# A new order for a step of a fused graph attention and gated update kernel

## The chip, the cores and the metric

The kernel runs on one core of a Trainium2 chip. The metric is the device time of one execution in microseconds (us). Engine names are those of the profile: PE is TensorE, DVE is VectorE, ACT is ScalarE, POOL is GpSimd, and SP is SyncE, which here only issues transfers.

## The reference

Eight graphs of 1024 nodes with 256 features each go through two layers. The first is attention over the graph's edges, with 8 heads of width 32; the second gathers the neighbours' sum and updates each node by gates. In short:

```
q, k, v = x @ Wq + bq, x @ Wk + bk, x @ Wv + bv          # heads of 32
scores  = q k^T / sqrt(32), -inf where adj == 0
h       = softmax(scores) v @ Wo + bo
x1      = layernorm(h + x) * gamma0 + beta0
weight  = (adj == label) / (count of the label in the row + 1e-8)     # labels 1 to 4
out     = relu((weight @ x1, by label) @ Wd.T + bd)
r, z    = sigmoid(out @ Wri.T + x1 @ Wrh.T + b), sigmoid(out @ Wzi.T + x1 @ Wzh.T + b)
n       = tanh(out @ Wni.T + bni + r * (x1 @ Wnh.T + bnh))
result  = layernorm((1 - z) * n + z * x1) * gamma1 + beta1
```

The adjacency entries that the inputs hold are 0 and 1, so only label 1 gathers anything. Both kernels compute the update for label 1 alone and count at the end whether any other entry was seen; a general branch, which does not run here, would then redo it.

## The kernel before, in words

Everything is one program with an instruction list for each engine, written out by hand; semaphores tie the lists together. There is no scheduler: the order of an engine's work is the order of the source, and an instruction that waits holds up all that stand behind it on its engine.

The program makes steps. A step for graph b has two stages.

Stage A (`phase_a`) is the attention of graph b: four quarters (two groups g of four heads, two halves of the queries), each with eight key tiles, so 32 iterations q. In each, PE makes two pairs of score tiles (L415, 128x1024, into the PSUM buffers SP0 and SP1), ACT takes the exponential (L712), DVE masks it by a minimum with the edges (L895), and two iterations later PE multiplies it with the values (L435). Once a quarter PE spreads the reciprocal row sums (L448) and DVE normalises the quarter (L885). In between PE projects graph b+1 to q and k (`project`, L373, at the iterations of `PROJECT_AT`), ACT copies the result out of PSUM with its bias (L688), DVE rounds it to a high part (L854) and POOL subtracts to get the low part (L1108). SP copies the parts into stacks of 96 rows (L279), so that one matmul forms hi*hi + hi*lo + lo*hi.

Stage B (`phase_b`) finishes graph b: the output projection (L508), the addition of x with statistics on DVE (L962 to L971), the norm (DVE L978, POOL L1149 and L1151 for gamma and beta), the split of x1 into three bf16 parts (ACT L773 and L779, POOL L1156 and L1163), edge counts (L524) and their reciprocals turned to rows (L533), the sums over neighbours (L553, 48 matmuls for each half of the nodes), `wd` (L575), and for each of four blocks six gate products (L587) with blends on ACT and DVE. Between these, `score_tiles` makes 64 tiles of 128x1024 for graph b+1, which give every row's maximum and sum: PE (L489), DVE adds the mask and takes the maximum (L926), ACT takes the exponential and the sum (L737). Only two PSUM buffers and two SBUF buffers serve these tiles, so PE, DVE and ACT move in step. The maxima are then turned, written to memory and read back into the stacks (L340, L343) as a row for stage A. `finish` (PE L396, DVE L863 to L874, POOL L1114 to L1128) does the last norm and the store.

A first step only prepares graph 0; a last one only finishes graph 7. The code says how the tiles are placed in stage B:

```
for i in range(4):
    ...                                  # output product i (L508)
    if i > 0:
        score_tiles(1)
        if prepare:
            values(n, i - 1)
```

The functions that the diff touches follow.

## Time and profile before

| | before |
|---|---|
| median of 3 runs | 2145.35 us (2138.22 to 2146.44) |
| the profiled execution | 2146.65 us, span 2144.6 us |
| PE busy | 1843.2 us, 86% of the span |
| DVE busy | 1703.3 us, 79% |
| ACT busy | 1407.5 us, 66% |
| POOL busy | 447.7 us, 21% |
| granted TensorE clock, mean | 0.906 of full speed |
| DMA | 156.65 MB, mean 73 GB/s |

Busy time is the union of an engine's instructions over the whole span. Matmuls overlap and their ends are modelled, so a busy PE is not necessarily at its peak; the distance between the starts of two matmuls says more. The granted clock tells which share of 2.4 GHz TensorE had in a stretch: 0.50 is its lower level of 1.2 GHz, and values between the two are stretches with both. In the rows, `SP<-qst,kst` is a tile of the PSUM buffer SP made from the stacks, `ground` is the large SBUF area that holds probabilities in stage A and the gates in stage B, `turned` holds the attention's output and then the bf16 parts, GB are four PSUM banks. A bracket gives the idle time ahead of an instruction and what ended it. The letters SPq before a line are the transfer queue of SyncE.

### The profile page before, as it was taken

The numbers are of one execution on the slowest core, as the hardware profiler recorded it, in microseconds if no ns is written. First come the engines' busy times: TensorE is split into PE (matmuls) and PEld (weight loads), VectorE is DVE, ScalarE is ACT, GpSimd is POOL, SyncE is SP. The second block draws the span as 40 slices with busy tenths as digits, with TensorE's granted clock in tenths as the row PEclk, the third lists the DMA queues.
The fourth block names the chain that finished last, engine by engine and source line by source line (L and its number), as shares of the span: only waits on it lengthen the run. The fifth ranks groups of instructions, "written<-read, shape, count | busy, mean of one in ns | idle before, by whom it ended". The sixth has DMA issues, their size and how long they took to land. (4 is left out here: it accounts for less than half of the span.)

```text
span 2144.6 us, 23756 instructions
## 1 busy us (share of the span) xinstructions
PE 1843.2 (86%) x8438; PEld 903.8 (42%) x8461; DVE 1703.3 (79%) x2417; ACT 1407.5 (66%) x2069; POOL 447.7 (21%) x262
## 2 busy tenths in 40 slices
PE   4778989899898989989798998989899897989785
PEld 1423355335443345433553344433454335543332
DVE  2787888797887988789887878889887897879713
ACT  1795668675786758766686657867488575867411
POOL 1001130231303221131302313032311313021212
PEclk9658979999899989999899998999899997999998
DMA  6321323123121232113331231212321123300000
GB/s 177 86 98 61 82 86 108 70 66 73 64 83 70 69 79 100 53 65 77 91 108 70 51 87 50 99 70 69 79 99 50 70 62 105 109 31 11 1 20 20
DMA packets 56489, 156.65 MB, mean 73 GB/s; under 512 B 9376, under 2 KB 21536, under 8 KB 56352
## 3 DMA queue, kind: packets, MB, share of 16 engines
q1 hardware_dynamic: 51888, 138.33, 21.9%
q0 software_dynamic: 4480, 16.78, 2.1%
q8 instruction: 67, 1.10, 0.2%
q14 instruction: 54, 0.44, 0.1%
HBM read 87.70 MB, written 17.04 MB: 49 GB/s over the span
## 5 line engine op out<-in xcount | busy, mean ns | idle before, releaser
L737 ACT ACTIVATE scores<-scores,negmax 128x1024 f32<-128x1024 f32 x512 | 586.3, 1146 | 302.4 <-DVE negmax L926 301.8
L926 DVE CUSTOM_DVE_ANT_0 scores<-SP,bias 128x1024 f32<-128x1024 f32 x512 | 613.4, 1221 | 120.8 <-PE SP L489 79.7
L895 DVE TENSOR_TENSOR ground<-ground,edge 128x1024 f32<-128x1024 f32 x512 | 654.9, 1338 | 59.9 <-ACT ground L712 59.5
L712 ACT ACTIVATE ground<-SP 128x1024 f32<-128x1024 f32 x512 | 496.8, 1028 | 218.0 <-PE SP L415 212.9
L489 PE MATMUL SP<-kst,qst 96*128 96x512 f32 x1024 | 481.7, 566 | 93.3 <-DVE negmax L926 87.7
L415 PE MATMUL SP<-qst,kst 97*128 97x512 f32 x1024 | 365.2, 465 | 19.4 <-ACT ground L712 14.0
L435 PE MATMUL GB<-ground,vals 128*32 128x512 f32 x2048 | 286.6, 633 | 52.0 <-DVE ground L895 51.5
L489 PEld LDWEIGHTS SP<-kst,qst 96*128 96x128 f32 x1024 | 209.8, 222 | 276.1 <-DVE negmax L926 183.6
L415 PEld LDWEIGHTS SP<-qst,kst 97*128 97x128 f32 x1024 | 173.6, 195 | 254.8 <-ACT ground L712 193.9
L553 PE MATMUL GB<-edge,turned 128*128 128x512 bf16 x489 | 151.3, 388 | 17.4 <-POOL x1c L1163 9.5
L1114 POOL TENSOR_SCALAR small<-mv 128x4 f32<-128x4 f32 x16 | 12.2, 764 | 715.4 <-DVE mv L866 715.4
L435 PEld LDWEIGHTS GB<-ground,vals 128*32 128x32 f32 x2048 | 41.0, 110 | 158.7 <-DVE ground L895 120.5
L1108 POOL TENSOR_TENSOR scores<-scores 128x512 fp32r<-128x512 f32 x32 | 48.9, 1528 | 269.9 <-DVE scores L854 269.9
L553 PE MATMUL GB<-edge,x1c 128*128 128x512 bf16 x256 | 98.5, 385 | 0.0
L737 ACT ACTIVATION_READ_ACCUMULATOR scores<-scores,negmax 128x1 f32 x512 | 95.9, 187 | 0.0
L575 PE MATMUL GB<-ground,wd 128*128 128x512 f32 x128 | 68.5, 663 | 30.6 <-ACT ground L747 19.5
L1108 POOL TENSOR_TENSOR x1c<-x1c,adj_t 128x512 fp32r<-128x512 f32 x32 | 54.2, 1694 | 151.9 <-DVE adj_t L854 151.9
L1133 POOL TENSOR_TENSOR x<-x,row_bo 128x2048 f32<-128x2048 f32 x8 | 37.9, 4743 | 217.1 <-DMA x<-in_x 217.1
L373 PE MATMUL GB<-xT,w_q 128*128 128x512 f32 x128 | 68.2, 658 | 16.9 <-DMA xT<-in_xT 5.9
L553 PEld LDWEIGHTS GB<-edge,turned 128*128 128x128 bf16 x512 | 40.1, 99 | 80.8 <-issue 45.6
L508 PE MATMUL GB<-w_o,turned 128*128 128x256 f32 x256 | 66.0, 412 | 6.5 <-DVE turned L885 6.5
L373 PE MATMUL GB<-xT,w_k 128*128 128x512 f32 x128 | 65.3, 633 | 3.1 <-ACT x1c L688 1.6
(117 smaller groups left out, 2144.1 us busy)
## 6 DMA issues: line engine op xcount, KB each, us to landing
adj_n<-in_adj SPq DMA_DIRECT2D x64, 512.0 KB, 3.4
qst<-scores SPq DMA_DIRECT2D x192, 128.0 KB, 2.3
kst<-adj_t SPq DMA_DIRECT2D x128, 128.0 KB, 2.4
turned<-in_adjT SPq DMA_DIRECT2D x32, 512.0 KB, 4.8
xT<-in_xT SPq DMA_DIRECT2D x8, 1024.0 KB, 7.6
kst<-x1c SPq DMA_DIRECT2D x64, 128.0 KB, 2.4
adj_t<-in_adjT SPq DMA_DIRECT2D x16, 512.0 KB, 4.2
x1c<-in_adjT SPq DMA_DIRECT2D x16, 512.0 KB, 4.3
```

The lines of the kernel that those rows point to most:

```text
L373: last = pe.matmul(GB[2][:, :], w0["qk"[k]][:, c, g * P:(g + 1) * P], xT[:, c, nh * HALF:(nh + 1) * HALF], start=(c == 0), stop=(c == DC - 1))
L415: last = pe.matmul(SP[p % 2][:, e * HALF:(e + 1) * HALF], kst[g][0:SROW + 1, h, t * P:(t + 1) * P], qst[g][0:SROW + 1, h, nh * HALF:(nh + ...
L435: last = pe.matmul(GB[k % 2][h * HD:(h + 1) * HD, :], vals[:, tw, f:f + HD], probs[w % PSLOTS][:, h, :], start=(tw == 0), stop=(tw == NT - 1))
L489: last = pe.matmul(SP[u % 2][:, mh * HALF:(mh + 1) * HALF], qst[h // GH][0:KROWS, h % GH, t * P:(t + 1) * P], kst[h // GH][0:KROWS, h % GH ...
L508: last = pe.matmul(GB[i % 2][:, t * D:(t + 1) * D], hT[:, c, (2 * i + t) * P:(2 * i + t + 1) * P], w0["o"][:, c, :], start=(c == 0), stop= ...
L553: last = pe.matmul(GB[2 + dh][:, :], part[:, k, dh * P:(dh + 1) * P], edge[:, k, cols], start=(k == 0 and e == 0), stop=(k == NT - 1 and e ...
L575: last = pe.matmul(GB[2 + oh][:, :], wd[:, c, oh * P:(oh + 1) * P], aggT[:, c, mh * HALF:(mh + 1) * HALF], start=(c == 0), stop=(c == DC - 1))
L712: act.activation(probs[q % PSLOTS][:, 2 * hp:2 * hp + 2, :], SP[p % 2][:, :].rearrange("p (h n) -> p h n", h=2), ACT.Exp).then_inc(s["prob ...
L737: act.activation(scores[u % SLOTS][:, :], scores[u % SLOTS][:, :], ACT.Exp, scale=-1.0, bias=negmax[:, h, t:t + 1], accum_out=rowsum[:, h, ...
L895: dve.tensor_tensor(tile, tile, bc(edge[:, t, j % NH * HALF:(j % NH + 1) * HALF], [P, 2, HALF]), ALU.min).then_inc(s["prob_masked"], 1)
L926: dve.tensor_tensor_reduce(out=scores[u % SLOTS][:, :], in0=SP[u % 2][:, :], in1=bias[t % 2][:, :], scale=-1.0, scalar=-NEG_INF, op0=ALU.a ...
L1108: pool.tensor_tensor(lows_r[k][:, cols], lows[k][:, cols], highs_r[k][:, cols].bitcast(F32), ALU.subtract).then_inc(s["lo_made"], 1)
```

## The change

The arithmetic stays that of the reference, and the tiling too. What differs is where things stand and who does them.

- The 64 score tiles of a step are made in blocks of four heads (`BLOCKS`, `ORDER`): the first group's tiles run two row tiles ahead of the second group's. The maxima of the first group are turned and sent off on their own (`turn_shift`, `SHIFT_AT`), before the second group ends. Four mask tiles are kept instead of two.
- The second group's stacks are filled in three pieces (`move_second`).
- Projections: ACT writes the high part from PSUM, already rounded, and DVE forms the low part from PSUM in one operation (`low_part`); DVE's cast and POOL's subtraction go.
- The output product's bias enters as a bf16 matmul of three rows (`bo_rows`), and POOL's addition to x goes. The first norm's gamma and beta are folded into `wd`, the bias of `wd` and ACT's copy of the turned x1; POOL's four multiplications and additions go.
- Counts, half of the reciprocals and two of four output products stand in stage A, as do the first two score tiles (q = 32 and 33).
- The first four token tiles are normalised ahead of the others (`norm(0)`, `norm(1)`), and the neighbour sums (`neighbours`) take the parts in the order in which they are finished. For the second four DVE also makes the first bf16 part.
- In stage B's last blocks up to two score tiles stand behind each product (`more_tiles`).
- The first step waits for 5 loads instead of 17; the others are made later.

The core of the diff:

```diff
-PROJECT_AT = (8, 10, 12, 14, 21, 23, 25, 27)
+PROJECT_AT = (8, 11, 14, 17, 20, 23, 26, 28)
 PSLOTS = 3
+BIAS_SLOTS = 4
...
+BLOCKS = [(0, 0), (1, 0)] + [x for t in range(2, NT) for x in ((t, 0), (t - 2, 1))] + [(NT - 2, 1), (NT - 1, 1)]
+ORDER = [(t, g * GH + h) for t, g in BLOCKS for h in range(GH)]
+LAST_OF = [max(u for u, (_, h) in enumerate(ORDER) if h // GH == g) for g in range(G)]
...
+SHIFT_AT = LAST_OF[0] + 3
...
+                def move_second():
+
+                    if update:
+                        sp.wait_ge(s["st_ps"], up("st_ps", 3 * PAIRS // 4))
+                    move_part(1, 0, slice(0, HALF))
+                    if update:
+                        sp.wait_ge(s["st_ps"], up("st_ps", PAIRS))
+                    move_part(1, 1)
+                    move_part(1, 0, slice(HALF, N))
 
...
+                def attended(i):
+
+                    if not attend:
+                        return
+                    bank = 3 - i % 2
+                    if i == 0:
+                        if not before:
+                            pe.wait_ge(s["bo_in"], 64)
+                        pe.wait_ge(s["att_sb"], up("att_sb", 3))
+                        pe.wait_ge(s["rec_sb"], up("rec_sb", 4))
+                    if i == 1 and prepare:
+                        pe.wait_ge(s["lo_made"], up("lo_made", 8))
+                    if i == 2:
+                        pe.wait_ge(s["att_sb"], up("att_sb", 4))
+                    if i >= 2:
+                        pe.wait_ge(s["y_sum"], up("y_sum", i - 1))
+                    pe.matmul(GB[bank][:, :].rearrange("p (t d) -> p t d", t=2), ones[0:3, :], bc(bo_rows[:, :], [3, 2, D]),
+                              start=True, stop=False)
+                    for t in range(2):
+                        for c in range(DC):
+                            last = pe.matmul(GB[bank][:, t * D:(t + 1) * D], hT[i // 2][:, c, (2 * (i % 2) + t) * P:(2 * (i % 2) + t + 1) * P],
+                                             w0["o"][:, c, :], start=False, stop=(t == 1 and c == DC - 1))
+                    last.then_inc(s["y_ps"], 1)
...
+                        if q == 6:
+                            pe.wait_ge(s["edge_made"], up("edge_made", 0))
+                            pe.wait_ge(s["rec_sb"], up("rec_sb", 1))
+                            for m in range(NT):
+                                for k in range(NT):
+                                    last = pe.matmul(GB[3][:, 2 * m:2 * m + 2], edge[:, k, m * P:(m + 1) * P], ones[:, 0:2],
+                                                     start=(k == 0), stop=(k == NT - 1))
+                            last.then_inc(s["cnt_ps"], 1)
+                        if q == 13:
+                            pe.wait_ge(s["recip_made"], up("recip_made", 1))
+                            pe.wait_ge(s["rec_sb"], up("rec_sb", 2))
+                            turn_counts(0, 3)
...
+                        if q == 30:
+                            attended(0)
+                        if q == 31:
+                            if before and not more_to_come:
+                                pe.wait_ge(s["fin_normed"], up("fin_normed", 4))
+                            attended(1)
...
+                    values(n, 0)
+                    score_tiles(1)
+                    attended(2)
+                    score_tiles(1)
+                    attended(3)
+                    for i in range(1, 4):
+                        values(n, i)
...
+                    if attend:
+                        pe.wait_ge(s["y_sum"], up("y_sum", 4))
+                        pe.wait_ge(s["x1a_made"], up("x1a_made", 1))
+                    for dh in range(DC):
+                        neighbours(0, dh, 0, 0, first=True)
+                    score_tiles(2)
+                    if attend:
+                        pe.wait_ge(s["x1a_late"], up("x1a_late", 4))
+                    for dh in range(DC):
+                        neighbours(0, dh, 1, 0)
...
-                            tiles = int(q < 3)
+                            more_tiles = ((1, 1, 1, 1, 1, 1), (1, 1, 1, 1, 1, 1), (2, 1, 2, 1, 2, 1), (2, 2, 2, 1, 2, 0))[q]
...
+                                act.activation(x1Ts[mh][:, dh, :], GB[2 * mh + dh][:, :], ACT.Identity, bias=beta0[:, dh:dh + 1],
+                                               scale=gamma0[:, dh:dh + 1]).then_inc(s["x1T_sb"], 1)
...
-                def high_part(n, i):
+                def low_part(n, i):
 
                     g, k, nh = i // 4, i // 2 % 2, i % 2
                     cols = slice(nh * HALF, (nh + 1) * HALF)
-                    dve.wait_ge(s["proj_sb"], up("proj_sb", i + 1))
-                    if update and i == 0:
-                        dve.wait_ge(s["exp_made"], up("exp_made", 0))
-                        dve.wait_ge(s["more_read"], up("more_read", 0))
-                    dve.tensor_copy(highs_r[k][:, cols], lows[k][:, cols]).then_inc(s["hi_made"], 1)
+                    bank = 2 if update else 2 + i % 2
+                    dve.wait_ge(s["hi_made"], up("hi_made", i + 1))
+                    dve.scalar_tensor_tensor(stage_lo[g][k][:, cols], GB[bank][:, :], col[("bq", "bk")[k]][:, g:g + 1],
+                                             stage_hi[g][k][:, cols].bitcast(F32), ALU.add, ALU.subtract).then_inc(s["lo_made"], 1)
...
+                def norm(e):
+
+                    if not attend:
+                        return
+                    dve.wait_ge(s["rstd_made"], up("rstd_made", e + 1))
+                    if e == 1:
+                        dve.wait_ge(s["y_ps"], up("y_ps", 4))
+                        for i in range(4):
+                            dve.tensor_scalar(x1a[1][:, i, :], x1[:, 4 + i, :], mv[:, 4 + i, 0:1], rstd[:, 4 + i:5 + i],
+                                              ALU.subtract, ALU.mult).then_inc(s["x1a_late"], 1)
+                    for i in range(4 * e, 4 * e + 4):
+                        if e == 1:
+                            dve.wait_ge(s["x1a_late"], up("x1a_late", i - 3))
+                        dve.tensor_scalar(x1[:, i, :], x1[:, i, :], mv[:, i, 0:1], rstd[:, i:i + 1],
+                                          ALU.subtract, ALU.mult).then_inc(s["normed"], 1)
...
-                            finish_norm(before + 1, (0, 1))
+                        normalise(QUARTERS - 1)
+                    add_x(1)
+                    score_tiles(2)
+                    add_x(2)
+                    add_x(3)
+                    norm(0)
+                    score_tiles(1)
+                    if not update:
+                        for i in range(6, 8):
+                            low_part(n, i)
+                    norm(1)
+                    score_tiles(9)
...
-                    pool.tensor_tensor(x1[:, :, :], x1[:, :, :], bc(row["bo"][:, :], [P, NT, D]), ALU.add).then_inc(s["biased"], 1)
-                        pool.tensor_tensor(x1[:, half, :], x1[:, half, :], bc(row["g0"][:, :], [P, 4, D]), ALU.mult).then_inc(s["scaled"], 1)
-                        pool.tensor_tensor(x1[:, half, :], x1[:, half, :], bc(row["b0"][:, :], [P, 4, D]), ALU.add).then_inc(s["x1_made"], 1)
-                    pool.tensor_tensor(lows_r[k][:, cols], lows[k][:, cols], highs_r[k][:, cols].bitcast(F32),
-                                       ALU.subtract).then_inc(s["lo_made"], 1)
```

How PE's instructions stand at the end of stage A and the start of stage B, in a step with both (SP0 and SP1 are the two score buffers, kst and qst the stacks, `ground,vals` the weighted values, w_o and w_v the output and value products). Before:

```order
L415 MATMUL SP0<-qst1,kst1 128x512 x2
L415 MATMUL SP1<-qst1,kst1 128x512 x2
L435 MATMUL GB1<-ground,vals 32x512 x12
L508 MATMUL GB0<-w_o,turned 128x256 x4
L508 MATMUL GB1<-w_o,turned 128x256 x4
L489 MATMUL SP0<-kst0,qst0 128x512 x2
L387 MATMUL GB2<-w_v,xT 128x256 x4
L508 MATMUL GB0<-w_o,turned 128x256 x4
L489 MATMUL SP1<-kst0,qst0 128x512 x2
L387 MATMUL GB3<-w_v,xT 128x256 x4
L508 MATMUL GB1<-w_o,turned 128x256 x4
```

And now, from the same last pair of stage A on:

```order
L527 MATMUL SP0<-qst1,kst1 128x512 x2
L527 MATMUL SP1<-qst1,kst1 128x512 x2
L551 MATMUL GB1<-ground,vals 32x512 x4
L485 MATMUL GB2<-bo_rows,ones 128x512
L489 MATMUL GB2<-w_o,turned 128x256 x4
L422 MATMUL SP0<-kst0,qst0 128x512 x2
L551 MATMUL GB1<-ground,vals 32x512 x4
L422 MATMUL SP1<-kst0,qst0 128x512 x2
L551 MATMUL GB1<-ground,vals 32x512 x4
L465 MATMUL GB0<-w_v,xT 128x256 x4
L422 MATMUL SP0<-kst0,qst0 128x512 x2
L485 MATMUL GB3<-bo_rows,ones 128x512
```

An output product now stands ahead of the last two weighted values, and the first two score tiles stand between them.

DVE at the same place, from the addition of x to the tiles behind the norm (`ISA scores,negmax` is one score tile's maximum, `ISA negmax` its read-out). Before:

```order
L926 ISA scores1,negmax<-SP1,bias0 128x1024
L926 ISA negmax 128x1
L962 TENSOR_TENSOR x1<-GB1,x1 128x512
L968 BN_STATS stats<-x1 128x6 x2
L971 BN_AGGR mv<-stats 128x2 x2
L926 ISA scores0,negmax<-SP0,bias0 128x1024
L926 ISA negmax 128x1
L926 ISA scores1,negmax<-SP1,bias0 128x1024
L926 ISA negmax 128x1
L978 TENSOR_SCALAR x1<-x1,mv,rstd 128x256 x8
L926 ISA scores0,negmax<-SP0,bias0 128x1024
```

And now:

```order
L1106 TENSOR_TENSOR x1<-GB3,x1 128x512
L1112 BN_STATS stats<-x1 128x6 x2
L1115 BN_AGGR mv<-stats 128x2 x2
L1106 TENSOR_TENSOR x1<-GB2,x1 128x512
L1112 BN_STATS stats<-x1 128x6 x2
L1115 BN_AGGR mv<-stats 128x2 x2
L1130 TENSOR_SCALAR x1<-x1,mv,rstd 128x256 x4
L1182 ISA scores1,negmax<-SP1,bias0 128x1024
L1182 ISA negmax 128x1
L1125 TENSOR_SCALAR turned<-x1,mv,rstd 128x256 x4
L1130 TENSOR_SCALAR x1<-x1,mv,rstd 128x256 x4
```

The eight normalisations in a row have become four, a tile, and eight, of which four write the bf16 part.

PE in the last block of stage B and at the start of the next stage A (w_rh to w_zi are gate products, `ident,shift_r` the turned maxima). Before:

```order
L587 MATMUL GB1<-ground,w_zi 128x512 x2
L632 MATMUL SP0<-ident,shift_r 64x128
L587 MATMUL GB2<-ground,w_rh 128x512 x2
L587 MATMUL GB3<-ground,w_nh 128x512 x2
L587 MATMUL GB2<-ground,w_ri 128x512 x2
L587 MATMUL GB0<-ground,w_ni 128x512 x2
L587 MATMUL GB1<-ground,w_zh 128x512 x2
L587 MATMUL GB1<-ground,w_zi 128x512 x2
L415 MATMUL SP0<-qst0,kst0 128x512 x2
```

And now:

```order
L721 MATMUL GB3<-ground,w_nh 128x512 x2
L422 MATMUL SP0<-kst1,qst1 128x512 x2
L422 MATMUL SP1<-kst1,qst1 128x512 x2
L721 MATMUL GB2<-ground,w_ri 128x512 x2
L422 MATMUL SP0<-kst1,qst1 128x512 x2
L422 MATMUL SP1<-kst1,qst1 128x512 x2
L721 MATMUL GB0<-ground,w_ni 128x512 x2
L422 MATMUL SP0<-kst1,qst1 128x512 x2
L721 MATMUL GB1<-ground,w_zh 128x512 x2
L422 MATMUL SP1<-kst1,qst1 128x512 x2
L422 MATMUL SP0<-kst1,qst1 128x512 x2
L721 MATMUL GB1<-ground,w_zi 128x512 x2
```

Nine of the second group's tiles now stand between the six products that stood alone.

## Rows read from the trace of the kernel before

**Rows 1.** Busy time by stage. Columns: stretch, its length, engines' busy us, clock, DMA share, GB/s.

```profile
165.70:265.90 100.20, 94.47 (x544) 37.25 (x544) 86.72 (x75) 67.63 (x76) 17.14 (x9) 0.92 0.25 68
...
666.60:768.80 102.20, 92.89 (x554) 36.52 (x552) 93.79 (x88) 69.93 (x81) 27.52 (x16) 0.97 0.22 57
768.80:915.90 147.10, 129.85 (x501) 74.26 (x505) 118.71 (x212) 105.50 (x178) 29.29 (x17) 0.92 0.28 90
...
1920.50:2011.40 90.90, 81.30 (x522) 30.85 (x520) 85.59 (x80) 65.85 (x73) 15.27 (x8) 0.92 0.02 7
```

**Rows 2.** PE in order of time, inside stage A. Columns: start, length, instruction.

```profile
740.34 1.99 PE L373 MATMUL GB<-xT,w_q 128*128 128x512 f32 x4
741.76 1.49 PE L415 MATMUL SP<-qst,kst 97*128 97x512 f32 x4
...
746.54 1.98 PE L373 MATMUL GB<-xT,w_k 128*128 128x512 f32 x4
```

**Rows 3.** PE in order of time, in the middle of stage B.

```profile
815.27 0.83 PE L489 MATMUL SP<-kst,qst 96*128 96x512 f32 x2
815.94 0.61 PE L553 MATMUL GB<-edge,turned 128*128 128x512 bf16 x2
...
851.70 1.03 PE L489 MATMUL SP<-kst,qst 96*128 96x512 f32 x2
...
853.88 1.03 PE L489 MATMUL SP<-kst,qst 96*128 96x512 f32 x2
```

**Rows 4.** PE in order of time, at both ends of a stage A.

```profile
674.71 1.94 PE L435 MATMUL GB<-ground,vals 128*32 128x512 f32 x8 [2.36 <-DVE ground L895]
...
767.72 1.07 PE L435 MATMUL GB<-ground,vals 128*32 128x512 f32 x8 [1.20 <-DVE ground L895]
769.60 3.72 PE L508 MATMUL GB<-w_o,turned 128*128 128x256 f32 x16 [0.81 <-DVE turned L885]
```

**Rows 5.** Busy time of stage B in three stretches; columns as in Rows 1.

```profile
768.80:815.00 46.20, 35.17 (x184) 25.68 (x186) 38.58 (x73) 27.27 (x45) 20.20 (x11) 0.78 0.32 83
815.00:905.90 90.90, 84.69 (x293) 44.07 (x294) 75.58 (x133) 74.42 (x128) 7.84 (x6) 0.98 0.23 81
905.90:915.90 10.00, 9.99 (x24) 4.51 (x25) 4.54 (x8) 3.81 (x7) 1.25 (x1) 1.00 0.58 205
```

**Rows 6.** All engines in order of time, around the first norm.

```profile
785.12 6.79 DVE L978 TENSOR_SCALAR x<-x,mv,rstd 128x256 f32<-128x256 f32 x8
...
786.58 2.44 POOL L1149 TENSOR_TENSOR x<-x,row_g 128x1024 f32<-128x1024 f32 x1 [1.59 <-DVE x L978]
...
793.10 2.36 PE L489 MATMUL SP<-kst,qst 96*128 96x512 f32 x4 [6.56 <-DVE negmax L926]
```

**Rows 7.** Stretches of 8 us; columns as in Rows 1, the clock stands third from the end.

```profile
674.00:682.00 8.00, 7.29 (x32) 3.07 (x32) 7.47 (x7) 2.13 (x3) 0.00 (x0) 0.64 0.00 0
...
794.00:802.00 8.00, 7.06 (x49) 3.58 (x49) 7.42 (x14) 6.84 (x13) 2.71 (x2) 0.50 0.19 66
802.00:810.00 8.00, 7.53 (x55) 5.78 (x53) 6.15 (x13) 7.72 (x13) 4.25 (x2) 0.53 0.01 3
```

**Rows 8.** DVE's normalisation, line 978: shortest, median and longest in ns.

```profile
L978 DVE TENSOR_SCALAR x<-x,mv,rstd x64: 400/407/2496, 283.9 to 2029.7; 128x256 f32<-128x256 f32 x64
```

**Rows 9.** The page's costliest groups: count, busy us and mean ns, idle time before.

```profile
L926 DVE CUSTOM_DVE_ANT_0 scores<-SP,bias 128x1024 f32<-128x1024 f32 x512 | 613.4, 1221 | 120.8 <-PE SP L489 79.7
...
L712 ACT ACTIVATE ground<-SP 128x1024 f32<-128x1024 f32 x512 | 496.8, 1028 | 218.0 <-PE SP L415 212.9
```

**Rows 10.** SP's transfer queue in order of time, at the end of stage A.

```profile
763.35 7.49 SPq L279 DMA_DIRECT2D qst<-scores  x12
```

**Rows 11.** PE in order of time, in the first step and at the first stage A.

```profile
58.55 1.19 PE L489 MATMUL SP<-kst,qst 96*128 96x512 f32 x2 [4.66 <-DMA qst<-scores]
...
165.72 2.05 PE L415 MATMUL SP<-qst,kst 97*128 97x512 f32 x4 [5.29 <-DMA qst<-shift_scratch]
```

**Rows 12.** PE in order of time, at the last graph's first neighbour sum.

```profile
2043.67 0.63 PE L553 MATMUL GB<-edge,turned 128*128 128x512 bf16 x1 [9.47 <-POOL x1c L1163]
```

1044 lines of the change are left out of this document (591 added, 453 removed).

## The prediction

> **What bounds the kernel now.** I read busy time by stretch first, since the page's shares (PE 86%, DVE 79%, ACT 66%) are averages over stages with different limits. The first attention stage starts at 165.7 us, the eighth at 1920.5 [rows 1], so a step takes (1920.5 - 165.7) / 7 = 250.7 us. In the step that I use, stage A (attention, 102.2 us) and stage B (finishing one graph while the next one's score tiles are made, 147.1 us) load DVE with 93.8 + 118.7 = 212.5 us, ACT with 175.4 and PE with 222.7 [rows 1]. PE is the fullest, but part of its busy time is spent at a lower clock or with modelled ends. So I priced its work by starts at the full clock.
>
> A projection in stage A takes 1.42 us and two iterations (scores and weighted values of eight heads' tiles) 6.20 - 1.42 = 4.78 us, 2.39 each [rows 2]. 32 iterations are 76.5, 8 projections 11.4, denominators and transposes about 4.5 (estimate from their matmul counts): 92 us of work in 102. In stage B a gate product with the tile beside it takes 2.18 us, a tile amid the bf16 neighbour sums 0.67 [rows 3], and two products of two token tiles each (output or values) 3.72 with the modelled end [rows 4], so about 1.75 apiece. With 0.66 for a tile a product counts 2.18 - 0.66 = 1.52: 28 products 42.6, 64 tiles 42.2, 8 output and value products 14, 96 bf16 matmuls at about 0.22 (512 columns at 2.4 GHz and a gap) 21, small ones 7: 126 us in 147. Of the step's 250.7 us, PE works 218; the other 33 are waits and low clock. That is what can be won, and DVE (212) and ACT (175) stand close beneath, so not all of it.
>
> Where the 33 us lie: stage B by three stretches [rows 5]. The last 10.0 us are pure gate products. The middle 90.9 us carry 46 tiles, 22 products and the sums, 87 us of work: 4 lost. The first 46.2 us, up to the first neighbour sum, hold 18 tiles, 8 products, counts and reciprocals, 18 x 0.66 + 14 + 3.7 = 29.6: 17 lost. There the order of time shows one cause: DVE's eight normalisations take 6.79 us beside POOL's scaling by gamma and beta, PE waits 6.56 us for the tile queued behind them [rows 6], and then the granted clock is 0.50 and 0.53, nearly all of it the 1.2 GHz level, from 794 to 810 [rows 7]. The rest is mainly stage A's start (PE waits 2.36 us for the first masked pair [rows 4] and runs at a mean clock of 0.64 in the 8 us around it [rows 7]) and its end (1.20 and 0.81 us for the last mask and the last normalisation [rows 4]).
>
> **The change part by part**, per step:
>
> 1. Start of stage B. Counts, one half of the reciprocals and two of the four output products now stand in stage A; the first tiles stand beside the last weighted values. The first norm's scale and shift are folded into later operations, so POOL's four large operations go; the sums begin with four token tiles that are normalised first. One of eight normalisations is 0.41 us (median) alone [rows 8], so four take about 1.4 and the second group of eight about 2.6. Behind them wait only the next tiles, and PE has three value products (5.2), a reciprocal turn, a tile and eight sums (1.7) to do meanwhile, about what DVE needs for two additions, the first norm, a tile and the second norm. I keep 3 us of waits: 17 - 3 = 14 won. If that cover fails, the 6.56 us come back.
>    DVE's normalisation rows go from 0.400 to 2.496 us [rows 8]: two of eight are stretched by the length of one POOL operation. The Trainium skill (SBUF — State Buffer, section SBUF: two separate sides) says that DVE and GpSimd take a shared port pair as an exclusive lock and that the loser "fully blocks"; this trace agrees, with 2.50 against 0.41. It speaks against one part of the change: POOL's subtraction for the first four tiles now meets DVE's second norm. By it the second norm is one POOL operation (about 2.1) longer, and if nothing covered it, 7 x 2.1 = 15 us would come on top of my time.
> 2. Stage A carries more: counts 1.8, half the reciprocals 0.9, two output products 3.5, two tiles 1.3. They come out of stage B, so only their waits cost: at iteration 13 PE waits for ACT's copy of the denominators, which stands behind that iteration's two exponentials; bounds 0 and three ACT operations of about 1.03 [rows 9], 3.1; I take half, 1.5. The bias of the output product becomes a bf16 matmul, 4 x 0.22 = 0.9 more.
> 3. Projections: DVE forms the low part from PSUM (8 x about 0.7) in place of a cast (8 x 0.43), and POOL's subtraction goes, whose stretches lengthened DVE's masks. DVE: +2 and about -4. PE leads there, so nothing is counted. The bank is held for one DVE operation longer; projections now stand three iterations apart, which hides it.
> 4. Start of stage A. Its first buffers are released earlier and POOL no longer adds the bias row to x beside DVE's last blend. Today's loss there is 2.36 us of waiting [rows 4] and 0.36 x 8 = 2.9 of low clock [rows 7], 5.3 in all (bounds of the gain 0 and 5.3). Almost half of it is the pipeline's own filling, which stays: 3 won. End of stage A: tiles and value products stand between the last masks: 2 of 2.0 [rows 4], of which I count 1.5.
> 5. The middle. 59 tiles instead of 46 stand from the first neighbour sum on, some beside the last six products, that run alone now. PE's work there is 59 x 0.66 + 28 x 1.52 + 23 = 104.5 us, DVE's tiles alone are 59 x 1.22 = 72 by the row's mean [rows 9] and with its blends, edges and statistics 94 to 98. Close coupling over two buffers costs more: I take 6 lost instead of 4 (bounds 3 and 14, where DVE and PE took turns). In return a product beside a tile is 1.52, not 1.72: 6 x 0.2 = 1.2 won. Net -1.
> 6. Stack copies on SP: the second group's last 24 stand behind the last score pair, as 24 do today; twelve take 7.49 us to issue [rows 10], so they end some 17 us later. The first tile of that group is now the thirteenth, some 23 us after. Behind them on the same queue stand only the loads of adjacency rows, which are due no sooner. Nothing counted; uncovered it would be a wait of one stretch, see below.
>
> Per step 14 - 1.5 - 0.9 + 3 + 1.5 - 1 = 15.1; times seven 106 us.
>
> **Prologue.** The first tile waits until 58.55 us for copies, and the first attention stage starts at 165.72 after 5.29 us for the shift's trip through memory [rows 11]. Five loads instead of 17 precede the projections, which use two banks and need no POOL: some 19 us earlier at the first tile, but the second group's 36 copies and the late weights on the same queue push back the thirteenth tile, which leaves 7. The trip of the first group's shift is now hidden: 5. Together 12 (bounds 4 and 20).
>
> **Last graph.** No tiles cover anything here. PE's first neighbour sum starts at 2043.67, after 9.47 us for POOL [rows 12], 33 us after the last weighted values. In the new order the chain is: last additions +6, first norm +8, copy +9, sums at the low clock from there, second norm and remaining parts while they run; they should be complete some 20 us sooner. With stage A's start and end: 24 (bounds 14 and 30).
>
> Sum: 106 + 12 + 24 = 142. The profiled execution took 2146.65 us (span 2144.6), 1.3 above the runs' median of 2145.35; from it 2146.65 - 142 = 2004.7, from the median 2003. I forecast **2004 us**, about 7% less.
>
> **Rivals.**
> - *The waits come back elsewhere* (0.20). For it: three engines at 208, 175 and 218 us; once the first stretch is dense, ACT and DVE have to take tiles at 2 us each in the middle, and their fixed orders may not match. Against it: the middle loses only 4 of 90.9 us today. Then a step gains 6: 42 + 12 + 20 = 74, 2073 us.
> - *Nearly all waits go* (0.14): a step at 218 + 9 (pipeline filling and coupling), 24 gained: 168 + 14 + 26 = 208, 1939 us. Against it: DVE has 208 of 227 us.
> - *A second cold stretch* (0.05), slower: if stack copies or their source buffers are late, the thirteenth tile stops PE, and all orders behind it, for 6 us or more, and the clock falls as after the 6.56 us of rows 6 and 7. Such a stop costs 6.6 plus half of the 16 us of rows 7, 14.6. If today's stop stays as well, a step loses 14.6 and gains 6: 7 x 8.6 = 60 against 32 from the ends, 2175 us. It decides from a landing 23 us after the last score pair; I expect 17.
> - *The change does not do what it says* (0.06): additions and norms are so late that PE still waits for the first sum. Only the ends and the transitions gain, some 35 us, 2112 us.
>
> The Trainium skill (TensorE: Matmul & The Clock Gate, Part 1) takes the low clock for the default that activity lifts. Rows 7 agree as far as they go, with 0.50 behind the wait of rows 6. By the rule the third rival's stop is no cheaper than I priced it, and a new order with many short waits could bring the same price without one long wait.
>
> **How the numbers follow.** Forecast 0.55 (own range 1965 to 2045), rivals as given. Range for 8 in 10: 1940 to 2080. What a measurement can tell is 0.5%, 11 us, so 2134.6 to 2156. Faster: 0.55 + 0.20 + 0.14 + 0.04 of the last rival = 0.93, less 0.01 for unlisted mishaps: 0.92; same 0.03; slower 0.05.
>
> **What would show it.** Right: starts of stage A some 235 us apart; no PE wait above 3 us before the first neighbour sum, granted clock near 1 there; normalisations of 0.41 us with one or two of 2.5; stage A about 103 us and stage B 132; last neighbour sums complete by some 23 us after the last weighted values. Wrong: a PE wait on stack copies at the thirteenth tile, middle stretches with DVE and PE both under 85% busy, or a stage A well above 105 us.

## The result

The changed kernel takes 2075.87 us (median of 4 runs, 2073.45 to 2079.33) where the kernel before took 2141.78 on the same chip: ratio 0.9697, 95% interval 0.9661 to 0.9732. It is 3% faster, 66 us, where 142 were forecast. Of the profile, first its size, TensorE's busy time and the granted clock in tenths over 40 slices:

```profile
span 2077.8 us, 24065 instructions
PE 1825.3 (88%) x8509; PEld 882.3 (42%) x8509; DVE 1668.7 (80%) x2474; ACT 1404.1 (68%) x2061; POOL 240.7 (12%) x174
PEclk8558999999999999999999999999999999999997
```

The eight attention stages start at 162.7, 403.1, 652.6, 897.8, 1140.1, 1386.5, 1631.6 and 1874.0 us. A step is (1874.0 - 162.7) / 7 = 244.5 us, not 250.7; so 43 us come from the seven steps, 3 from the prologue and 20 from the last graph (203.8 for 224.1). Busy time by stretch (columns as in rows 1): stage A with its last weighted values, the start of stage B up to the first neighbour sum, the middle up to the next attention stage, two stretches of 8 us inside it, and the last graph.

```profile
652.60:759.00 106.40, 100.83 (x648) 43.21 (x647) 92.88 (x101) 72.39 (x87) 10.73 (x7) 0.97 0.31 83
759.00:772.80 13.80, 13.80 (x69) 11.10 (x66) 12.56 (x31) 6.47 (x12) 3.84 (x5) 1.00 0.53 134
772.80:897.80 125.00, 107.62 (x354) 54.05 (x353) 102.08 (x175) 96.02 (x163) 16.04 (x10) 0.97 0.20 68
...
780.40:788.40 8.00, 5.26 (x20) 2.20 (x19) 7.13 (x9) 5.91 (x10) 4.01 (x3) 0.87 0.41 133
...
796.40:804.40 8.00, 7.51 (x35) 3.74 (x34) 6.99 (x12) 6.87 (x11) 0.00 (x0) 1.00 0.22 69
...
1873.96:2077.80 203.84, 167.48 (x878) 75.03 (x877) 123.71 (x169) 87.61 (x105) 36.30 (x26) 0.91 0.06 19
```

The start of stage B, 46.2 us with a clock of 0.78 before [rows 5], is 13.8 us at full clock, TensorE busy throughout. The stretches at 0.50 and 0.53 [rows 7] are gone. The middle, 100.9 us in which 4 were lost [rows 5], is now 125.0 us with TensorE busy for 107.6. It has 13 more score tiles than before, some 9 us at the prediction's 0.66 us a tile; the rest of the increase is loss. TensorE in order of time shows the first neighbour sum at 772.78 behind an unbroken row of work, and then its waits (the bracket ends a line: idle time before it, and who ended it):

```profile
766.24 5.34 PE L465 MATMUL GB<-w_v,xT 128*128 128x256 f32 x24
771.42 1.05 PE L496 MATMUL GB<-ident,counts 128*128 128x128 f32 x8
772.23 0.71 PE L422 MATMUL SP<-kst,qst 96*128 96x512 f32 x2
...
776.88 0.73 PE L422 MATMUL SP<-kst,qst 96*128 96x512 f32 x2 [1.72 <-DVE negmax L1182]
...
785.24 0.73 PE L422 MATMUL SP<-kst,qst 96*128 96x512 f32 x2 [2.74 <-DVE negmax L1182]
...
852.29 1.98 PE L709 MATMUL GB<-ground,wd 128*128 128x512 f32 x4 [2.77 <-ACT ground L915]
...
867.12 0.72 PE L422 MATMUL SP<-kst,qst 96*128 96x512 f32 x2 [1.92 <-DVE negmax L1182]
...
876.36 0.28 PE L435 MATMUL SP<-ident,shift_r 128*32 128x128 f32 x1 [1.22 <-DVE negmax L1182]
```

With a dozen smaller ones the waits in the middle sum to 17 us, none longer than 2.8. Some 13 us of them are for a score tile whose PSUM buffer VectorE has not read yet. VectorE and GpSimd around the first two:

```profile
768.05 1.35 DVE L1130 TENSOR_SCALAR x<-x,mv,rstd 128x256 f32<-128x256 f32 x4
...
770.46 1.38 DVE L1125 TENSOR_SCALAR turned<-x,mv,rstd 128x256 bf16<-128x256 f32 x4
771.75 3.21 DVE L1130 TENSOR_SCALAR x<-x,mv,rstd 128x256 f32<-128x256 f32 x4
...
781.47 2.44 DVE L1175 TENSOR_SCALAR bias<-adj_n 128x1024 bf16<-128x1024 int32 x1
...
771.57 2.27 POOL L1435 TENSOR_TENSOR ground<-x,turned 128x1024 f32<-128x1024 f32 x1 [1.91 <-issue]
775.04 2.52 POOL L1435 TENSOR_TENSOR ground<-x,turned 128x1024 f32<-128x1024 f32 x1 [1.20 <-DVE x L1130]
779.13 4.24 POOL L1441 TENSOR_TENSOR x1c<-ground,turned 128x1024 bf16<-128x1024 f32 x2 [1.57 <-ACT turned L902]
```

Four scalings of one form take 1.35 us alone and 3.21 beside GpSimd's remainder, where the first of them takes 2.24 and the other three 0.40 each. One mask row (0.69 us elsewhere) takes 2.44. Before, the eight scalings with their 6.79 us [rows 6] were the same thing.

### The profile page after: what moved, and what is told of

Its sections match the earlier page's. It is cut to its first block and busy times, and to the rows that moved or that the text cites. A ratio compares the mean times of both kernels' runs of the same rounds, so it can differ in the third digit from the quotient of the medians.

```text
span 2077.8 us, 24065 instructions
## 1 busy us (share of the span) xinstructions
PE 1825.3 (88%) x8509; PEld 882.3 (42%) x8509; DVE 1668.7 (80%) x2474; ACT 1404.1 (68%) x2061; POOL 240.7 (12%) x174
## 5 line engine op out<-in xcount | busy, mean ns | idle before, releaser
L1182 DVE CUSTOM_DVE_ANT_0 scores<-SP,bias 128x1024 f32<-128x1024 f32 x512 | 615.8, 1222 | 149.3 <-PE SP L422 111.8
L1143 DVE TENSOR_TENSOR ground<-ground,edge 128x1024 f32<-128x1024 f32 x512 | 621.4, 1267 | 85.9 <-ACT ground L856 85.5
L422 PE MATMUL SP<-kst,qst 96*128 96x512 f32 x1024 | 446.6, 531 | 128.7 <-DVE negmax L1182 116.3
L527 PE MATMUL SP<-qst,kst 97*128 97x512 f32 x1024 | 366.9, 467 | 15.7 <-ACT ground L856 15.3
L422 PEld LDWEIGHTS SP<-kst,qst 96*128 96x128 f32 x1024 | 193.4, 207 | 329.9 <-DVE negmax L1182 216.4
L613 PE MATMUL GB<-edge,turned 128*128 128x512 bf16 x512 | 128.0, 393 | 3.8 <-ACT turned L971 3.3
L709 PE MATMUL GB<-ground,wd 128*128 128x512 f32 x128 | 63.3, 619 | 20.0 <-ACT ground L915 20.0
L449 PE MATMUL GB<-xT,w_q 128*128 128x512 f32 x128 | 65.9, 642 | 12.7 <-PEq L266 12.3
L613 PEld LDWEIGHTS GB<-edge,turned 128*128 128x128 bf16 x512 | 46.1, 101 | 70.2 <-issue 24.7
L613 PE MATMUL GB<-edge,x1c 128*128 128x512 bf16 x256 | 66.6, 401 | 1.9 <-POOL x1c L1441 1.9
L721 PE MATMUL GB<-ground,w_nh 128*128 128x512 f32 x128 | 60.9, 598 | 6.9 <-ACT ground L929 6.9
L1216 DVE SCALAR_TENSOR_TENSOR ground<-ground 128x512 f32<-128x512 f32 x32 | 24.3, 758 | 52.7 <-ACT ground L946 52.7
L721 PE MATMUL GB<-ground,w_ni 128*128 128x512 f32 x128 | 66.4, 644 | 0.0
```

Of the source, the lines that this page charges most:

```text
L422: last = pe.matmul(SP[r % 2][:, mh * HALF:(mh + 1) * HALF], qst[g][0:KROWS, h % GH, t * P:(t + 1) * P], kst[g][0:KROWS, h % GH, mh * HALF: ...
L449: last = pe.matmul(GB[bank][:, :], w0["qk"[k]][:, c, g * P:(g + 1) * P], xT[:, c, nh * HALF:(nh + 1) * HALF], start=(c == 0), stop=(c == D ...
L527: last = pe.matmul(SP[p % 2][:, e * HALF:(e + 1) * HALF], kst[g][0:SROW + 1, h, t * P:(t + 1) * P], qst[g][0:SROW + 1, h, nh * HALF:(nh + ...
L613: mm = pe.matmul(GB[2 + dh][:, :], part[:, dh * P:(dh + 1) * P], edge[:, 4 * e + k, mh * HALF:(mh + 1) * HALF], start=(first and k == 0), ...
L709: last = pe.matmul(GB[2 + oh][:, :], wd[:, c, oh * P:(oh + 1) * P], aggT[mh][:, c, :], start=(c == 0), stop=(c == DC - 1))
L721: mm = pe.matmul(GB[bank][:, :], w1[w][:, c, o], v[:, c, :], start=(first and c == 0), stop=(last and c == DC - 1))
```

## What the experiments showed

All are edits of the changed kernel unless said. Beside each time stands its ratio to the kernel before, measured along with it; the changed kernel's own is 0.9697. A step is the mean distance of attention stages in the profiled run (244.5 for the changed kernel), and the middle runs from the first neighbour sum to the next attention stage, 123.4 to 129.1 us in the seven steps of the changed kernel, 125.1 on average. Where an edit halves or narrows an operation, its other columns are left out.

### What the middle takes when VectorE is never late

Every score tile's VectorE and ScalarE instruction works on half its columns:

```diff
-dve.tensor_tensor_reduce(out=scores[u % SLOTS][:, :], in0=SP[ring(u) % 2][:, :], ...
+dve.tensor_tensor_reduce(out=scores[u % SLOTS][:, 0:HALF], in0=SP[ring(u) % 2][:, 0:HALF], ...
-act.activation(scores[u % SLOTS][:, :], scores[u % SLOTS][:, :], ACT.Exp, ...
+act.activation(scores[u % SLOTS][:, 0:HALF], scores[u % SLOTS][:, 0:HALF], ACT.Exp, ...
```

> VectorE's and ScalarE's instruction of every score tile work on 512 of its 1024 columns (row maxima are a constant, one reciprocal is a product); TensorE's work, every order and every wait stay. A tile then costs VectorE 0.65 us and not 1.15, ScalarE 0.8 and not 1.3. It asks what the middle of stage B takes when neither of them can be late. Theory 1 (what is lost over TensorE's work is all VectorE's and ScalarE's lateness): the middle falls from 125 to the work of 105 plus a few, a step from 245 to 229, the kernel to about 2076 - 7 x 16 - 14 in the prologue's tiles = 1950 (1930 to 1975). Rival 2 (TensorE's work was undersized; it is simply longer among tiles): the middle stays over 118, kernel over 2020. Rival 5 (TensorE's clock takes the gain back, as the run with two parts suggests): clock under 0.93 and middle 112 or more.

1917.33 us (0.8949), below theory 1's range of 1930 to 1975: the steps gave 19.6 us each and not 16, and the prologue 24.6. The middle took 104.9 to 105.1 us in all seven steps, at full clock:

```profile
705.76:810.68 104.92, 101.04 (x350) 53.75 (x351) 69.38 (x173) 71.47 (x161) 16.63 (x10) 1.00 0.24 81
```

So the prediction's 104.5 us of TensorE work in the middle was right, the 20 us above it are lateness of the others, with the clock that TensorE loses by it (0.97 for 1.00), and rivals 2 and 5 fall. With VectorE's half alone:

```diff
 (VectorE's line as above; ScalarE's exponential stays whole)
```

> As the run with half tiles, but only VectorE's instruction of a tile works on half the columns; ScalarE's exponential stays whole at 1.33 us a tile. Theory 1 in the form that the runs so far leave (VectorE's lateness is the loss, ScalarE's free time is real): nearly all of that run's gain stays, steps of 225 to 228, 1930 (1915 to 1945). Rival 8 (both are needed: ScalarE is late as well once VectorE is not): steps of 232 or more, 1965 or more.

1973.72 us (0.921), step 231.2:

```profile
961.72:1072.03 110.31, 103.02 (x353) 53.44 (x353) 69.26 (x173) 94.85 (x161) 16.86 (x10) 1.00 0.23 77
```

VectorE's tile carries 14.7 of the 20 us; the other 5.4 go only when ScalarE's tile is halved too. The forecast of 225 to 228 a step was too low, and rival 8's 232 nearly right. Less work for ScalarE while VectorE's tile is whole, in another of its operations:

```diff
-act.activation(adj_t[i % 4], adj_t[i % 4], ACT.Square, bias=minus_half[:, :], ...
+act.activation(adj_t[i % 4][:, 0:64], adj_t[i % 4][:, 0:64], ACT.Square, bias=minus_half[:, :], ...
```

> ScalarE's eight looks through the turned mask work on 64 of 1024 columns: 8 x 0.95 = 7.6 us of ScalarE less a step, all of it in the middle; orders and waits stay. Theory 1 (all three engines share the ring): about a quarter comes through, 2 us a step, 2062 (2055 to 2072). Rival 6 (VectorE's amount of work is what counts; ScalarE has 23% of its time free): within 4 us of 2076.

2076.91 us (0.9693): ScalarE's busy time fell by 6 us a graph (1404.1 to 1356.1 us in all, less than the 7.6 expected), and that brings nothing. ScalarE's score tile was not halved alone, so what it costs while VectorE is late is not shown.

### Less work for TensorE, less for VectorE, a third buffer

```diff
-    for dh in range(DC):
-        neighbours(0, dh, 0, 2)
...
-        neighbours(0, dh, 1, 2, last=True)
 (and the same part of the second half's sums)
```

> The third bfloat16 part is left out of both neighbour sums, on the changed kernel (2076 us): 32 matmuls fewer a graph, 9.0 us of TensorE in the middle of a used stage B. Theory 1 (the loss in the middle is coupling: TensorE, VectorE and ScalarE pass tiles in order over two PSUM tiles, and a bundle on one stops the others): part of it comes back as waits, the middle goes from 125 to about 120 us, whole kernel 2076 - 7 x 5 - 9 = 2032 (2020 to 2045). Rival 2 (TensorE's own work is the bound, and the rest is pipeline noise): nearly all of it, 2076 - 8 x 9 = 2004. Rival 3 (VectorE's 102 us are the bound): nothing in the seven steps, 9 us in the last graph, 2067.

2083.34 us (0.9732, interval 0.9689 to 0.9775), no gain at all: the last graph is 6 us shorter, and the steps are 246.6.

```profile
771.14:898.54 127.40, 106.62 (x322) 53.08 (x321) 100.90 (x175) 96.41 (x163) 16.07 (x10) 0.93 0.19 67
```

32 matmuls fewer, and TensorE is as busy as before, at a clock of 0.93 for 0.97. VectorE's 101 us have not changed, so TensorE stood longer (20.8 us for 17.4) and ran slower in between. Rival 3 comes nearest, with nothing gained in the steps; theory 1 had given 5 us a step.

```diff
-dve.scalar_tensor_tensor(nT[:, oh, :], rT[:, oh, :], 1.0, nT[:, oh, :], ...
+dve.scalar_tensor_tensor(nT[:, oh, 0:64], rT[:, oh, 0:64], 1.0, nT[:, oh, 0:64], ...
 (and so join and combine)
```

> The five VectorE operations of a gate quarter (reset, join, three of combine) work on 64 of 512 columns; the instructions, their order and their waits stay. Each falls from 0.69 to some 0.15 us: 20 x 0.54 = 11 us of VectorE a graph. Theory 1 (coupling): these are the short bundles between tiles, so the tile ring is held up less often: 4 us a step, and 6 in the last graph: 2076 - 28 - 6 = 2042 (2030 to 2055). Rival 2 (TensorE bound): 2 us a step at most, 2056 or more. Rival 3 (VectorE bound): one for one, 2076 - 8 x 11 = 1988.

2054.69 us (0.9601). VectorE lost 8 us of work in the middle, and the middle is 4.3 us shorter (119.5 to 121.2 in the seven steps), a step 3.1:

```profile
764.94:884.46 119.52, 105.89 (x353) 53.65 (x353) 93.26 (x175) 95.78 (x163) 16.25 (x10) 0.99 0.21 71
```

This is at the upper end of theory 1's range of 2030 to 2055 and far from rival 3's 1988: VectorE's amount counts in the middle, at about a half.

```diff
-SLOTS = 2
+SLOTS = 3
```

> Three SBUF score tiles instead of two between VectorE and ScalarE (room is made by three bias slots for four and by the use of one gate weight for two products, whose values are then wrong and whose times stay). Theory 1: the tight ring is the one of two PSUM tiles between TensorE and VectorE, which this leaves alone; in the middle VectorE waited for ScalarE's tile 2.4 us only and TensorE 11.5 for VectorE's: 1 to 2 us a step, 2065 (2055 to 2076). Rival 4 (the SBUF ring between VectorE and ScalarE is what stops the tiles): 5 us or more a step, 2040 or less.

2065.53 us (0.9648), in theory 1's range. In the profiled run the first stage A is 8 us earlier and the steps are 244.0, so the buffer helps the prologue, whose tiles do nothing but follow each other, and not the steps.

### Where VectorE stands, and for whom

```diff
 if e == 0:
+    pool.wait_ge(s["normed"], up("normed", NT))
     pool.wait_ge(s["x1a_made"], up("x1a_made", 1))
```

> GpSimd begins the first remainder (x1 less its first bfloat16 part, 2.27 us) only when VectorE has done norm(1), so no long GpSimd operation stands beside VectorE's eight scalings. Theory C (a GpSimd operation on wide tiles slows some of VectorE's: the four scalings took 3.21 us beside one, 1.35 without; a mask row 2.44 us beside one, 0.68 without): norm(1) takes 2.7 and not 4.6 us, TensorE's first wait of 1.72 us in the middle goes, but the parts x1b and x1c come 3 us later, so that the wait only moves: within 7 us of 2076, with L1130 x4 at 1.35 us in norm(1). Rival: the scalings are slow for another reason (bank or buffer), 3.2 us still.

2053.46 us (0.9574): one wait more on GpSimd, 22 us less in all. The groups by line, busy time and mean ns, first of the changed kernel, then of this one:

```profile
L1175 DVE TENSOR_SCALAR bias<-adj_n 128x1024 bf16<-128x1024 int32 x64 | 52.6, 823 | 13.3 <-DMA adj_n<-in_adj 13.3
L1130 DVE TENSOR_SCALAR x<-x,mv,rstd 128x256 f32<-128x256 f32 x64 | 34.6, 602 | 0.0
```

```profile
L1175 DVE TENSOR_SCALAR bias<-adj_n 128x1024 bf16<-128x1024 int32 x64 | 45.2, 706 | 13.4 <-DMA adj_n<-in_adj 13.4
L1130 DVE TENSOR_SCALAR x<-x,mv,rstd 128x256 f32<-128x256 f32 x64 | 21.9, 410 | 0.0
```

VectorE has 7.4 + 12.7 = 20 us back (and 1.8 in L1125), and a step is 241.3 us, 3.2 shorter. I had expected the wait only to move; the mechanism was right and its effect was misjudged. Two steps of this one execution, windows of their middles, show something else:

```profile
1003.02:1123.10 120.08, 105.97 (x354) 53.54 (x353) 98.76 (x173) 96.17 (x163) 17.35 (x10) 0.99 0.21 71
1482.00:1606.60 124.60, 108.98 (x353) 55.06 (x353) 98.84 (x173) 96.63 (x163) 17.38 (x10) 0.96 0.20 68
```

The instructions are the same. TensorE's waits are too, up to the last quarters (1.23 and 1.21, 0.87 and 0.87, 0.99 and 0.99, 2.77 and 2.77 us). Behind the last of these the same four matmuls take 1.98 us in one step and 2.80 in the other, where the granted clock is 1.00 and 0.79 over the next 8 us:

```profile
1077.58 1.98 PE L709 MATMUL GB<-ground,wd 128*128 128x512 f32 x4 [2.77 <-ACT ground L915]
...
1556.60 2.80 PE L709 MATMUL GB<-ground,wd 128*128 128x512 f32 x4 [2.77 <-ACT ground L915]
```

From there the second falls behind. Over the middle that is 4.5 us: 3.0 of them the same work at the lower clock (108.98 us busy for 105.97), 1.5 more waiting.

```diff
-pool.tensor_tensor(rest[:, half, :], x1[:, half, :], x1a[e], ALU.subtract)
+pool.tensor_tensor(rest[:, half, 0:16], x1[:, half, 0:16], x1a[e][:, :, 0:16], ALU.subtract)
 (and so x1c and the last norm's scale and shift)
```

> GpSimd's wide operations (the remainders of x1 and the last norm's scale and shift, six or eight a step) work on 16 of 256 columns, so some values are wrong; all else stays. Theory C in full (VectorE's two-input and scaling operations on SBUF stand until a wide GpSimd operation ends): beyond the norm and one mask row (3.7 us) also one masking in stage A that took 4.7 us beside GpSimd's 2.37 + 3.25 us; VectorE's busy time falls by 8 us a step or more, steps of 236 to 239, 2030 (2020 to 2045). Rival (GpSimd's wait had already taken all there is, 2053): 2050 or more.

2031.21 us (0.9469), in theory C's range; its steps of 239.3 us lie just above the 236 to 239 given, and VectorE's busy time fell by 6 us a graph (1668.7 to 1619.4 us in all), not 8. The masking in stage A went from a mean of 1267 to 1218 ns, and its shortest, median and longest from the first of these lines to the second:

```profile
L1143 DVE TENSOR_TENSOR ground<-ground,edge x512: 1173/1220/3415, 165.1 to 1962.7; 128x1024 f32<-128x1024 f32 x171
...
L1143 DVE TENSOR_TENSOR ground<-ground,edge x512: 1174/1218/1227, 163.8 to 1923.1; 128x1024 f32<-128x1024 f32 x171
...
L1143 DVE TENSOR_TENSOR ground<-ground,edge 128x1024 f32<-128x1024 f32 x512 | 596.7, 1218 | 98.4 <-ACT ground L856 97.7
```

That is 25 us more of VectorE that stood beside GpSimd: 14 of the changed kernel's 512 maskings took over 1.4 us, and each of them overlapped GpSimd's last scale or shift. Of the 45 us, 9 are the last graph's (194.5 us for 203.8), whose last scale and shift are narrow. GpSimd's remainders also come sooner in this run, which was not separated; TensorE had waited for them 1.9 us in the whole changed kernel. Was the cost in the kernel before as well? Its own GpSimd, with the same wait ahead of its first gamma product:

```diff
 (kernel before)
-pool.wait_ge(s["normed"], up("normed", 4 * (e + 1)))
+pool.wait_ge(s["normed"], up("normed", NT))
```

> The kernel before with one wait: GpSimd begins to scale the first half of x1 by gamma only when VectorE has normalised all eight row blocks. There the eight scalings took 6.79 us, of which 5 stood after GpSimd's operation of 2.44 us had begun. If this cost the kernel before what it costs the changed one (22 us): 2120. Expected instead: VectorE is done 3 us sooner, but in the stretch in which TensorE waits for the parts of x1 anyway, and GpSimd's own chain to them starts 1.5 us later: 2141, within 12 us, rather slower.

2138.71 us, ratio 0.9984 (0.9963 to 1.0006): nothing. The groups by line, then VectorE and TensorE in order of time:

```profile
L919 DVE TENSOR_SCALAR bias<-adj_n 128x1024 bf16<-128x1024 int32 x64 | 59.2, 925 | 0.0
L978 DVE TENSOR_SCALAR x<-x,mv,rstd 128x256 f32<-128x256 f32 x64 | 21.3, 406 | 2.1 <-POOL rstd L1145 2.1
...
789.22 2.90 DVE L919 TENSOR_SCALAR bias<-adj_n 128x1024 bf16<-128x1024 int32 x1
...
785.56 0.98 PE L489 MATMUL SP<-kst,qst 96*128 96x512 f32 x2 [2.48 <-DVE negmax L926]
...
793.44 2.36 PE L489 MATMUL SP<-kst,qst 96*128 96x512 f32 x4 [2.86 <-DVE negmax L926]
```

The scalings fell from 54.3 us to 21.3, but the mask rows rose from 43.7 to 59.2, because GpSimd now met them, and VectorE's whole busy time fell by 11.5 us only (1703.3 to 1691.8). TensorE's wait of 6.56 us [rows 6] became two, of 2.48 and 2.86, and the middle of a step took 102.7 us for 100.9. So moving GpSimd gained nothing there; what taking its cost away altogether would gain was not tested.

### The order of the tiles

In the neighbour sums and beside the last twelve products TensorE does its tiles one by one, where they stood in pairs:

```diff
 for dh in range(DC):
     neighbours(0, dh, 1, 0)
-score_tiles(2)
+    score_tiles(1)
...
-more_tiles = (..., (2, 1, 2, 1, 2, 1), (2, 2, 2, 1, 2, 0))[q]
+more_tiles = (..., (1, 1, 1, 1, 1, 1), (1, 1, 1, 1, 1, 0))[q]
+inner_tiles = ((), (), ("rh", "ri", "zh"), ("rh", "nh", "ri", "zh"))[q]   # a tile between the two matmuls
```

> TensorE's order alone is changed, on the changed kernel: wherever it could, a pair of score tiles in the neighbour sums and beside the last twelve products is put one by one between groups of 4 (neighbours) or 2 (products) matmuls, as the kernel before had them in its neighbour sums. Counts, other engines' orders and waits stay. A tile costs TensorE 0.86 us and VectorE 1.15, so the second of a pair waits for VectorE (0.41 us, many times) if VectorE was not ahead. Theory 1: these small waits go and the bundles are bridged a little: 3 to 4 us a step of 245, 2050 (2040 to 2062). Rival 6 (VectorE has as much to do as TensorE there, in whatever order TensorE gives it): within 7 us of 2076.

2060.41 us (0.9611), 15 us less, at the upper end of theory 1's range, though a step of 242.3 is 2.1 us shorter and not 3 to 4. VectorE's waits for TensorE are down from 112 to 85 us over the kernel. Next, VectorE's own bundles broken up:

```diff
-norm(1)
-score_tiles(9)
+norm(1, 0)
+score_tiles(1)
+norm(1, 1)
+score_tiles(8)
 (and so the finished rows' statistics and scaling)
```

> VectorE's bundles are broken up by tiles: one tile between the two halves of norm(1), one between the two banks of the finished rows' statistics, one between the halves of their scaling. No operation is added or removed. Theory 1: the waits of 1.72, 2.74 and 1.92 us at 776.88, 785.24 and 867.12 in the middle shrink by half, 3 us a step: 2076 - 21 = 2055 (2045 to 2066). Rival 6 (what stops the ring in the middle is that VectorE has as much to do as TensorE in the last quarters, wherever its operations stand): within 7 us of 2076.

2081.42 us (0.9716): nothing, as rival 6 had it. Then the transposes, and the resets:

```diff
 if q == 2:
     turn_shift(0)
+if update and q == 1:
+    pe.wait_ge(s["s_made"], up("s_made", 2))
+    turn_x1(1)
...
-    if q == 1:
-        pe.wait_ge(s["s_made"], up("s_made", 2))
-        turn_x1(1)
 (one tile of this quarter moved ahead of it; ScalarE's copies ahead of its update gate)
```

> The second half's transposes of x1 go ahead of the second quarter's last product and its tile instead of behind them, and ScalarE's two copies of them ahead of the update gate. Theory 1: TensorE's wait of 2.77 us for ScalarE (the matmuls of Wd at 852.29) goes, and about 2 of it stay gained: 2 us a step, 2062 (2055 to 2070). Rival 6: the tiles behind it wait for VectorE instead, within 4 us of 2076.

2068.8 us (0.9651), in the range of theory 1; the wait of 2.77 is 0.94, and a step 0.9 shorter.

```diff
 score_tiles(2)
-reset(2)
 edges(6)
-score_tiles(2)
+score_tiles(1)
+reset(2)
+score_tiles(1)
 (and reset(3) one tile later)
```

> VectorE does reset(2) and reset(3) one tile later. In the changed kernel it stood 2.44 and 2.07 us before them for ScalarE's reset gate with tiles waiting behind. Theory 1: VectorE does the tile in that time, TensorE's waits of 1.22, 0.75 and 0.78 behind them shrink: 2 to 3 us a step, 2058 (2050 to 2068). Rival 7 (the tile is not there either, because TensorE gives it only behind the product that the reset needs): nothing, within 4 us of 2076.

2072.08 us (0.9663, interval 0.9624 to 0.9703), within rival 7's 4 us and not to be told from the changed kernel. VectorE's waits moved: 2.24 us for TensorE's tile in place of 2.44 for ScalarE's gate. The clock moved as well. Two of the seven middles:

```profile
521.20:642.60 121.40, 106.91 (x350) 54.03 (x350) 102.49 (x178) 95.98 (x163) 14.98 (x9) 0.97 0.21 70
761.60:887.60 126.00, 110.01 (x349) 55.92 (x351) 102.96 (x175) 96.14 (x163) 15.75 (x10) 0.95 0.20 67
```

Two took 121.4 us at 0.97, which is 3.7 less than the changed kernel's mean, and five 126.0 at 0.95, with the same instructions.

### The prologue

```diff
+else:
+    load_adj(0, 2)
 move_part(1, 0, slice(0, HALF))
...
 move_part(1, 1)
+if not update:
+    load_adj(0, 3)
```

> In the prologue alone the mask rows of blocks 2 and 3 are loaded ahead of and between the second group's 36 copies, not behind them. In the changed kernel VectorE waited 13.3 us for those rows (block 2, the ninth tile). Theory P (the queue's order cost the prologue its gain): tiles 9 to 12 go at 60 us, the thirteenth when the last copy lands at about 72, where it now starts at about 81: first stage A 8 us earlier (5 to 10), kernel 2068. Rival Q (the copies bound the thirteenth tile anyway and the tiles behind it run at a pace that gives nothing back): within 2 us of 2076.

In the changed kernel VectorE waited for the third block's mask rows, whose load stood behind the second group's 36 copies on the queue (VectorE, then SyncE's queue, in order of time):

```profile
73.01 0.69 DVE L1175 TENSOR_SCALAR bias<-adj_n 128x1024 bf16<-128x1024 int32 x1 [13.29 <-DMA adj_n<-in_adj]
...
68.74 0.59 SPq L287 DMA_DIRECT2D qst<-final  x1
69.38 1.08 SPq L303 DMA_DIRECT2D adj_n<-in_adj  x2
```

With the edit the thirteenth tile is what waits, as theory P said, and the first attention stage is at 153.6 for 162.7:

```profile
69.15 2.08 PE L427 MATMUL SP<-kst,qst 96*128 96x512 f32 x4 [7.54 <-DMA qst<-final]
```

The profiled run had a span of 2066.7, but the five timed runs lie between 2068.53 and 2081.3, median 2080.15 (0.9723). So 9 us in the prologue are shown in the trace, and the kernel's time alone does not show them.

### Together

Single tiles, sooner transposes and first loads:

```diff
 (the edits of "The order of the tiles" but the resets and the bundles, and the prologue's)
```

> The single tiles, the sooner transposes and the first loads of the prologue together. By the parts: 9 us (prologue, as its run's first stage A showed), 7 (transposes: 2069 against 2076), and what single tiles give (0 or 25): 2060 if rival 6 holds, 2035 if theory 1 does.

2052.4 us (0.9576), between the two. With the 15 us that the single tiles gave alone the parts add up to 2045, so 7 us of them are not there. With GpSimd's wait added:

```diff
+    pool.wait_ge(s["normed"], up("normed", NT))
```

> Single tiles, sooner transposes, first loads of the prologue, and GpSimd's wait for norm(1), together. The run without GpSimd's wait gave 2052, GpSimd's wait alone took 22 us off. If the causes are separate (theory 1 and theory C side by side): 2030 (2022 to 2036). If both runs took the same slack (rival 9): 2045 or more.

2029.5 us (0.9466), the sum of the parts, and steps of 238.9 or 239.0 us six times over. With the resets a tile later:

```diff
 (as above: reset(2) and reset(3) one tile later)
```

> The same with reset(2) and reset(3) a tile later on VectorE. With single tiles TensorE gives the third product's tiles sooner; alone the later resets gave 4 us (2072 against 2076), so 2026 against 2030 if they add, and within 2 us of the run without them if not.

2006.64 us (0.9362, interval 0.9332 to 0.9391): 23 us more, where alone the same edit gave 4, within the noise. It is the fastest version, 6.4% below the kernel before and 69 us below the changed one. Its middle, and GpSimd's remainders in it:

```profile
742.33:858.25 115.92, 104.30 (x354) 52.15 (x353) 100.53 (x173) 96.06 (x163) 17.35 (x10) 1.00 0.21 73
```

```profile
742.82 4.57 POOL L1448 TENSOR_TENSOR ground<-x,turned 128x1024 f32<-128x1024 f32 x2 [3.62 <-DVE x L1141]
```

Six of its seven middles are at full clock. They take 115.9 us, of which 104.9 are the floor. Last, the bundles split in this version:

```diff
 (the split of norm(1) and of the finished rows' operations, as above)
```

> The best version so far (2007 us) with norm(1), the finished rows' statistics and their scaling each split by a tile on VectorE. Alone on the changed kernel this did nothing (2081 against 2076). If bundles count once GpSimd's wide operations are out of their way (theory 1): 2 us a step, 1993 (1985 to 2001). Otherwise (VectorE is late by its amount of work between two tiles, 1.15 us a tile and 1 us of gates, and not by single bundles): within 4 us of 2007.

2049.53 us (0.9557), 43 us slower, which no theory had. The order of time shows one reason:

```profile
755.41:876.85 121.44, 107.72 (x354) 53.24 (x353) 101.21 (x174) 96.63 (x163) 16.97 (x10) 0.97 0.20 70
```

```profile
758.36 4.23 POOL L1458 TENSOR_TENSOR ground<-x,turned 128x1024 f32<-128x1024 f32 x2 [6.08 <-DVE x L1144]
...
762.86 1.23 DVE L1196 CUSTOM_DVE_ANT_0 scores<-SP,bias 128x1024 f32<-128x1024 f32 x1 [2.35 <-ACT scores L896]
```

GpSimd waits for the last scaling, which is now behind a tile. It starts 123.8 us after its step begins, not 120.0; 1.3 us of that were lost ahead of the first neighbour sum. ScalarE stands for the remainder, VectorE 2.35 us for ScalarE, and TensorE (1.47 and 0.79 us) for VectorE; the clock of the middle is 0.97 again. Of the middle's 5.5 us, 3.4 are more busy time of TensorE at that clock and 2.1 more idle time. That is a chain the trace shows; that it accounts for all of them was not tested.

## Why the prediction was off, step by step

- **Start of stage B (step 1): right.** The first sum starts 14.8 us after the last weighted values begin, without a wait, and the clock is 1.00. Stage A and the start of B take 244.5 - 125.1 = 119.4 us of a step; the prediction's step of 235.6 less its middle of 110.5 left 125.1 for them, so they came out 5.7 better.
- **The price of GpSimd beside VectorE: named and left out of the sum.** The prediction put it at 15 us by the Trainium skill (SBUF — State Buffer, section SBUF: two separate sides) "if nothing covered it". Little covered it: the wait that takes most of it away is worth 22, 3.2 a step. The trace agrees with the rule in more than the norm. The Trainium skill (SBUF — State Buffer, section Who interferes with whom) says that a VectorE operation with two inputs in SBUF contends with a GpSimd operation that reads SBUF, and that one with at most one such input does not, unless it runs in a mode that uses both port pairs. This case agrees on the first two: the masking, with two inputs in SBUF, had a mean of 1267 ns, and 1218 with GpSimd narrow, while the score tile, with one of its two inputs in PSUM, has 1222 and 1221. In which mode the scalings and mask rows ran, which have one tile in SBUF and did stand, no run here shows.
- **Stage A (steps 2 to 4): about right.** 106.4 us, with the first tiles in it. The 103 that the prediction names does not follow from its own terms: 102.2 and 7.5 of work moved in, 1.5 and 0.9 more, 3 and 1.5 less, are 107.6.
- **The middle (step 5): the step that failed.** The work was right, 104.5 against 104.92 measured with the others out of the way. The coupling was not: "6 lost instead of 4", measured 20 (bounds 3 and 14), of which VectorE's score tile alone carries 14.7. The 4 were carried over from the kernel before, where VectorE had 80 us of work in these 100.9 [rows 5]; now it has 102.1, or 98.8 with GpSimd's wait, beside 104.9 of TensorE's. Taken as a total, 94 to 98 in 110 us, it seemed to leave room. Over the next few tiles there is none. This is an estimate from starts in order of time: a tile costs TensorE 0.86 us beside a product and VectorE 1.15, and with 9 tiles to 6 products in a late quarter VectorE has 9 x 1.15 and some 5.3 of gates, edges and a mask row, 15.6 us, against TensorE's 9 x 0.86 + 6 x 1.32 = 15.7. The gain from single tiles fits this; that it is the next two tiles that count is argued and not shown by itself. Over seven steps: 14.6 too little for the middle, 5.7 too much for the rest, 62 us of the missing 76.
- **Copies on SP (step 6) and prologue: half right.** The copies did end in time in the steps. In the prologue the loads behind them were called "due no sooner"; the third block's rows were due at the ninth tile, and VectorE waited 13.3 us. 3 us won, not 12.
- **Last graph: about right,** 20 for 24. Its first neighbour sum still waits 3.34 us, for 9.47 before [rows 12].
- **Rivals.** The time that came is the first rival's, 2073, with its mechanism: the waits come back in the middle. It lies within the wide range of 1940 to 2080, near its end, and outside the forecast's own, 1965 to 2045. The rival was given 0.20, against 0.55 for the forecast, on the ground that the middle lost only 4 us.

What stays open: how the last 11 us of the best version's middle divide between VectorE and ScalarE, and why the later resets give 4 us alone and 23 in company. The clock has a part in the second: alone they left five of seven middles at 0.95, in company six of seven at 1.00. What lifts it in the one and not in the other is not shown.

## What to carry to other kernels

When a stall is taken out, what was hidden in it becomes a cost of its own, so price each other engine's excess as if nothing covered it, also that of a known lock, even where moving it gains nothing today. Compare engines over the next few tiles and not only by totals over a stage; halving one engine's work per tile in place is a cheap way to read the floor. And put the order's repairs together before judging them: one that does nothing alone can be worth 1% once the larger wait is gone, and one that looks harmless can cost 2%.

## What was not expected of the hardware

- TensorE's clock falls also where no wait is long. With no wait over 2.8 us the changed kernel's middles had means of 0.95 to 0.97 (between its levels of 1.2 and 2.4 GHz, which are 0.5 and 1), those with less TensorE work 0.92 to 0.95 and no time gained, those with half tiles, which idled 4 us in 105, 1.00 in every step. Leaving work out of the engine that seems fullest can be paid back in clock. The Trainium skill (TensorE: Matmul & The Clock Gate, Part 1) has the low clock as the default that activity lifts, and these rows agree in the main: 1.00 with 4 us idle in a middle, 0.97 with 17, 0.93 with 21.
- One program in one execution has steps of 238.9 and 244.6 us. Their middles, which hold 4.5 us of the difference, part behind one and the same wait of 2.77 us, after which the clock is 1.00 in one and 0.79 in the other; so a gain of 4 us a step has to be looked for in windows with their clock, and of the prologue's 9 us the timed median showed nothing.
- A VectorE scaling that meets a GpSimd operation does not run slower, it stands: GpSimd's of 771.57 ends at 773.84, and of VectorE's four, begun at 771.75, the first takes 2.24 us and the others 0.40 each. The mask row begun at 781.47 ends 0.5 us after GpSimd's pair, at 783.91.
